# A new order of every engine's steps in a cross-attention kernel, instructions unchanged

## What was changed

Only the numbers of `PLACES` are new; `BASE` and all code stay. Every pattern on every engine gets a new order, so no instruction, operand, buffer or wait is added or removed, apart from where it stands in its engine's program. The diff replaces all entries; this is the core of it that is spoken of below (a pair is the two halves of a weight tile, a row of eight is one number for each chunk or group).

```diff
     "pro": {
-        "x_load C": (-1.753, 5.540),
+        "x_load C": (11.0029813, 15.0718966),
...
-        "x_lo C": (13.190, 13.627, 15.646, 18.300, 19.947, 21.525, 22.520, 22.612),
+        "x_lo C": (15.3824902, 17.7155593, 20.0501712, 22.3870643, 27.0668252, 34.1181912, 36.4811162, 38.8503786),
...
         "w_lo kv": (
-            (-0.011, 13.186),
-            (24.405, 25.436),
...
+            (24.7269447, 29.414015),
+            (31.7661031, 41.2263102),
...
     "first": {
-        "stack": (52.701, 77.364, 82.777, 111.918, 118.414, 153.577, 168.308, 197.908),
+        "stack": (55.9395907, 73.6162757, 83.8592962, 106.0673344, 127.158065, 143.3059603, 166.7201736, 188.2562194),
...
         "w_load q": (
             None,
-            (42.845, 46.949),
-            (52.434, 52.712),
-            (58.529, 60.846),
-            (68.136, 70.358),
...
+            (48.5467138, 52.2693813),
+            (54.104486, 59.5591926),
+            (66.6601928, 70.1510584),
+            (78.7540481, 80.4572869),
...
     "mid": {
-        "v_load": (-11.038, 30.571, 56.573, 87.481, 97.941, 145.501, 150.413, 179.039),
-        "pv": (31.314, 51.805, 83.449, 109.798, 131.278, 159.868, 184.703, 217.027),
+        "v_load": (32.3317137, 35.6637137, 65.2709914, 78.4777398, 89.7246499, 127.5512073, 155.3341714, 188.5843414),
+        "pv": (35.9831884, 54.8554131, 80.2561472, 108.1973524, 132.3158844, 164.0129586, 190.3869989, 215.749834),
```

More of the change, by code:

```diff
@@ L23 @@
     "pro": {
[8 rows of a table removed]
[8 rows of a table added]
         "mm kv": (
[4 rows of a table removed]
[4 rows of a table added]
         ),
         "w_load kv": (
[L39 to L42, removed]
+            (8., 13.8),
+            (17.1020334, 13.0374389),
+            (39.0167876, 44.7841949),
+            (27.1854617, 35.1152251),
         ),
         "w_hi kv": (
[L45 to L48, removed]
+            (13.0365372, 15.7573284),
+            (18.4801152, 21.205112),
+            (48.2704274, 49.5804666),
+            (38.9116447, 44.2907399),
@@ L49 @@
         ),
         "w_lo kv": (
-            (-0.011, 13.186),
-            (24.405, 25.436),
-            (47.052, 48.130),
-            (40.073, 41.150),
-        ),
[L56 to L59, removed]
+            (24.7269447, 29.414015),
+            (31.7661031, 41.2263102),
+            (58.0366168, 62.9039687),
+            (50.7862758, 53.1981504),
+        ),
@@ L60 @@
+        "keep kv": (23.9321599, 29.389461, 56.0010233, 50.8820038),
+        "hi kv": (26.6606503, 32.1169072),
+        "lo kv": (45.992039, 55.6173836),
+        "store kv": (37.0660063, 46.6721171),
         "mm Q": (
-            (30.820, 32.580, 33.042, 33.504, 33.648, 34.428, 37.386, 38.682, 40.965, 41.309, 41.586, 41.629),
+            (32.1043749, 32.9195888, 33.7252513, 34.5214403, 35.3082519, 36.0857974, 36.8542012, 37.6135985, 38.3641328, 39.1059539, 39.8392161, 40.5640765),
         ),
@@ L63 @@
         "w_load Q": (
-            (23.287, 24.722),
+            (19.1279049, 25.1772921),
         ),
         "w_hi Q": (
-            (32.104, 35.773),
+            (25.2964051, 36.199354),
         ),
         "w_lo Q": (
-            (34.630, 38.930),
+            (43.6091746, 48.3891574),
         ),
[L72 to L77, removed]
+        "keep Q": (45.6216479,),
@@ L78 @@
+        "hi Q": (46.9460377,),
+        "lo Q": (60.4702928,),
+        "store Q": (50.4213104,),
+        "v_turn": (None, None, 57.7572669, 56.1887681),
+        "v_store": (None, None, 64.90596, 57.7617293),
     },
@@ L119 @@
+            (90.7121691, 98.8444032, 103.7950045, 108.6367155),
+            (112.7345564, 119.6260663, 124.1809879, 126.9918772),
+            (132.7393603, 142.3760685, 148.0009156, 152.5218427),
+            (157.7621369, 166.2014618, 170.3954884, 174.6361206),
+            (179.8254224, 186.0225527, 193.2207775, 198.6520218),
+            (205.0015976, 210.4836386, 216.062938, 221.795801),
+            (226.7132904, 231.7551685, 236.8945684, 241.0452576),
         ),
         "pv_out": (
-            (88.499, 88.976, 92.985, 94.480),
@@ L138 @@
-        "norm": (101.914, 120.115, 142.741, 168.028, 199.002, 218.942, 239.203, 258.449),
-        "o_store": (102.368, 127.704, 153.588, 176.935, 200.131, 219.621, 240.071, 256.394),
-        "mask": (24.296, 24.711, 21.366, 23.287),
[8 rows of a table removed]
+            (85.425549, 86.2587751, 87.9024879, 91.0570225),
+            (108.4772224, 109.2003814, 112.8444169, 114.3205366),
+            (131.7996253, 132.5537942, 133.3047951, 135.5441146),
+            (155.4967683, 156.1633772, 156.8313612, 160.8692391),
+            (177.3847646, 178.0772508, 181.5530291, 185.0728189),
@@ L149 @@
+        "norm": (105.4102884, 127.9416026, 146.147021, 173.784329, 201.37089, 222.7698484, 240.0054093, 265.3303673),
+        "o_store": (100.8949371, 123.5991596, 145.1088548, 164.9233872, 190.0631334, 208.4676625, 238.5160198, 258.2684794),
+        "mask": (33.1424337, 61.3566558, 29.177552, 31.1599929),
[8 rows of a table added]
         "mm kv": (
[4 rows of a table removed]
[4 rows of a table added]
         ),
         "w_load kv": (
[L156 to L159, removed]
+            (118.2924451, 120.0599262),
+            (130.730396, 134.3139829),
+            (139.7047842, 146.9120303),
+            (150.5184681, 159.5276298),
@@ L198 @@
             None,
-            (49.173, 53.107),
-            (57.894, 64.469),
-            (70.346, 72.139),
-            (79.020, 86.938),
-            (106.881, 109.065),
-            (115.595, 117.656),
-            (125.756, 132.246),
+            (52.1743713, 53.4569086),
+            (54.7289659, 59.7129212),
+            (80.1412734, 81.0544803),
+            (93.3379408, 97.0180127),
+            (107.7579504, 110.6512457),
+            (115.8075306, 118.8153575),
+            (128.7557891, 134.0523753),
         ),
@@ L208 @@
             None,
-            (50.099, 56.183),
-            (57.313, 68.834),
-            (71.861, 72.646),
-            (74.217, 78.560),
-            (98.755, 103.586),
-            (107.060, 122.012),
-            (122.638, 133.081),
-        ),
[4 rows of a table removed]
+            (65.3513108, 67.8048894),
+            (70.2643228, 72.7292001),
+            (80.1479811, 85.1132746),
+            (87.6022696, 90.0935257),
+            (97.574635, 100.0716332),
+            (107.5640624, 112.5588322),
+            (115.0551883, 127.5284867),
+        ),
[4 rows of a table added]
@@ L238 @@
+            (188.6573079, 202.1805692),
+            (206.8703106, 212.4181146),
+            (214.8117479, 224.3523648),
         ),
         "w_lo Q": (
-            (179.350, 184.439),
-            (193.032, 195.551),
-            (210.521, 211.432),
-            (224.028, 227.497),
-        ),
-        "keep Q": (200.399, 218.385, 221.207, 237.841),
-        "hi Q": (200.978, 218.385, 224.816, 242.087),
-        "lo Q": (210.532, 225.976, 238.368, 250.031),
-        "store Q": (203.660, 223.960, 237.553, 246.077),
@@ L249 @@
-        "v_turn": (None, None, 176.087, 203.512),
-        "v_store": (None, None, 176.693, 201.166),
-        "relay": (57.881, 78.267, 90.576, 100.419, 127.852, 136.445, 146.737, 172.661, 172.661, 186.454, 210.854, 214.268),
+            (180.252328, 187.9437917),
+            (195.7163515, 203.573913),
+            (206.2174341, 214.192858),
+            (219.5722541, 227.741454),
+        ),
+        "keep Q": (196.8129692, 215.6107207, 221.9867934, 239.161179),
+        "hi Q": (198.3333569, 220.3985723, 232.7417658, 242.5566764),
@@ L293 @@
+            (38.716771, 43.4182104, 49.059897, 55.7435314),
+            (59.65336, 65.6492243, 74.8902428, 81.0958952),
+            (84.1798452, 93.2188658, 97.1125214, 106.5050041),
+            (111.0289877, 118.012172, 123.0339433, 126.2800772),
+            (136.2735253, 141.4514537, 144.4249064, 158.7311625),
+            (166.6507079, 175.0254688, 179.8720511, 186.9249134),
+            (194.3368373, 199.8315588, 206.5360208, 211.2252458),
         ),
         "pv_out": (
-            (31.447, 34.117, 34.221, 36.304),
@@ L312 @@
-        "norm": (46.885, 77.984, 95.676, 127.971, 150.815, 182.586, 204.682, 233.883),
-        "o_store": (48.704, 74.476, 106.684, 129.161, 151.771, 186.489, 200.854, 224.222),
-        "mask": (-7.635, -2.710, 1.671, -15.257),
[11 rows of a table removed]
+            (32.1625101, 35.0905155, 35.8265038, 36.5633833),
+            (56.3034202, 57.0295858, 58.4852285, 59.217133),
+            (83.9028334, 84.8406372, 88.6263016, 89.5822173),
+            (114.2366626, 115.0575858, 115.8715555, 116.6787735),
+            (134.7076934, 137.5982668, 139.0453771, 139.7703325),
@@ new lines @@
+            (161.8387894, 162.5703402, 169.1116133, 171.9991672),
+            (187.2151599, 187.9463276, 188.6779853, 190.1421861),
+            (214.4294822, 219.6250464, 229.1451039, 229.8291564),
```

(276 more changed lines are left out.)

361 lines of the change are left out of this document (123 added, 238 removed), and 552 rows, old and new, of the table PLACES.

## What the kernel has to compute

```python
# hidden (8,512,1024), context (8,512,1024), mask (8,1,512,512), Wq, Wo (1024,1024), Wk, Wv (1024,256)
q = hidden @ Wq + bq
k = context @ Wk + bk
v = context @ Wv + bv
# q: (b, 8, 4, 512, 32); k, v: (b, 8, 512, 32)
scores = einsum('bkgld,bksd->bkgls', q, k) / sqrt(32) + mask
out = einsum('bkgls,bksd->bkgld', softmax(scores), v)
x = out.reshape(b, l, 1024) @ Wo + bo + hidden
y = (x - mean(x)) * rsqrt(var(x) + 1e-6) * gamma + beta
```

## Where the time went without the edit

| what | value |
| --- | --- |
| median of 3 runs (lowest to highest) | 1672.78 us (1671.54 to 1674.69) |
| profiled execution, span | 1673.9 us |
| TensorE (PE) busy | 1588.6 us, 95% of the span |
| VectorE (DVE) busy | 1448.8 us, 87% |
| ScalarE (ACT) busy | 1372.5 us, 82% |
| GpSimd (POOL) busy | 936.8 us, 56% |
| moved by DMA | 325.52 MB, mean 194 GB/s |

### Its profile

How to read it: one execution, slowest core, us unless ns; L and a number is a source line. 1 busy time by engine, 2 the same in 40 slices (tenths; PEclk the granted TensorE clock), 3 DMA queues, 4 the chain that set the end, 5 groups by cost and what they waited for, 6 DMA issues and landing times. The chain is left out here.

```text
span 1673.9 us, 38272 instructions
## 1 busy us (share of the span) xinstructions
PE 1588.6 (95%) x14048; PEld 1105.9 (66%) x14048; DVE 1448.8 (87%) x2773; ACT 1372.5 (82%) x3186; POOL 936.8 (56%) x731
## 2 busy tenths in 40 slices
PE   4799889999999999999999999999999999999996
PEld 3565556676667766676677676677666777667664
DVE  4599889789888997899978899889998899887986
ACT  4588878769988798878988789887997879896794
POOL 6325524437745477534865359553694547856383
PEclk9899999999999999999999999999999999999998
DMA  9999885467884879748885579857788487885422
GB/s 213 224 240 220 210 223 179 110 175 181 249 245 129 186 190 271 225 117 186 228 266 174 153 177 239 268 165 162 188 253 258 131 186 193 263 263 141 106 89 101
DMA packets 357434, 325.52 MB, mean 194 GB/s; under 512 B 145792, under 2 KB 248192, under 8 KB 357248
## 3 DMA queue, kind: packets, MB, share of 16 engines
q1 hardware_dynamic: 353472, 322.55, 72.6%
q10 hardware_dynamic: 3776, 0.54, 0.3%
HBM read 245.38 MB, written 83.89 MB: 197 GB/s over the span
## 5 line engine op out<-in xcount | busy, mean ns | idle before, releaser
L1881 PE MATMUL bank<-ring_hi,w_sb 128*128 128x512 f32 x2368 | 787.8, 398 | 16.3 <-issue 12.1
L1666 ACT ACTIVATE probs<-probs,shift 128x512 f32<-128x512 f32 x1024 | 730.3, 719 | 44.8 <-DVE shift L1768 44.2
L1768 DVE CUSTOM_DVE_ANT_0 probs<-bank,mask_l 128x512 f32<-128x512 f32 x1024 | 654.6, 678 | 96.5 <-PE bank L1942 81.2
L1551 POOL TENSOR_TENSOR w_sb<-w_raw,w_sb 128x512 fp32r<-128x512 f32 x320 | 413.5, 1299 | 447.2 <-ACT w_sb L1623 446.9
L1784 DVE STREAM_TRANSPOSE turned_p<-probs 128x2048 f32<-128x2048 f32 x256 | 588.3, 2302 | 60.8 <-ACT probs L1666 44.2
L1881 PEld LDWEIGHTS bank<-ring_hi,w_sb 128*128 128x128 f32 x2368 | 444.0, 189 | 138.9 <-issue 38.3
L1881 PE MATMUL bank<-ring_lo,w_sb 128*128 128x512 f32 x1184 | 467.9, 395 | 0.0
L1942 PE MATMUL bank<-k_stack,q_stack 96*128 96x512 f32 x1024 | 354.7, 416 | 18.2 <-DMA q_stack<-q_hi_d 7.1
L1962 PE MATMUL bank<-turned_p,v_all 32*32 32x512 f32 x8192 | 292.7, 604 | 13.0 <-issue 7.0
L1942 PEld LDWEIGHTS bank<-k_stack,q_stack 96*128 96x128 f32 x1024 | 189.6, 191 | 141.4 <-issue 61.3
L1881 PEld LDWEIGHTS bank<-ring_lo,w_sb 128*128 128x128 f32 x1184 | 224.3, 189 | 50.6 <-issue 5.9
(11 more groups left out here) (75 smaller groups left out, 967.2 us busy)
## 6 DMA issues: line engine op xcount, KB each, us to landing
w_raw<-w_d SPq DMA_DIRECT2D x144, 256.0 KB, 3.9
q_stack<-q_hi_d SPq DMA_DIRECT2D x128, 256.0 KB, 4.3
w_raw<-in_L_xattn_Wo_dram SPq DMA_DIRECT2D x128, 256.0 KB, 3.3
q_hi_d<-part_hi SPq DMA_DIRECT2D x64, 256.0 KB, 3.5
q_lo_d<-part SPq DMA_DIRECT2D x64, 256.0 KB, 3.8
q_stack<-q_lo_d SPq DMA_DIRECT2D x64, 256.0 KB, 4.2
v_all<-v_d SPq DMA_DIRECT2D x256, 64.0 KB, 2.8
out_dram<-y_sb SPq DMA_DIRECT2D x32, 512.0 KB, 4.7
```

What stands on the lines that cost most here:

```text
L1551: nc.gpsimd.tensor_tensor(w_sb[:, n % NW, 1, :, :], w_raw[:, n % NW, 1, :, :], w_sb[:, n % NW, 0, :, :].bitcast(F32), ALU.subtract).then_i ...
L1666: nc.scalar.activation(probs[:, st % 2, h, :], probs[:, st % 2, h, :], ACT.Exp, scale=-1.0, bias=shift[:, g % 2, i:i + 1], accum_out=sums[ ...
L1768: nc.vector.tensor_tensor_reduce(out=probs[:, st % 2, h, :], in0=S_ps[h][:, :], in1=mask_l[:, lb, :], scale=-1.0, scalar=HIGHEST, op0=ALU. ...
L1881: mm = nc.tensor.matmul(C[c][:, :], w_sb[:, n_w, (1, 0, 0)[third], d % 4, :], (hi, lo, hi)[third], start=(n == 0), stop=(n == 23))
```

## Expected

TensorE was taken to bound the kernel, busy 1588.6 of 1673.9 us, with at most 85.3 us idle to win back. The terms summed as 1672.8 + 2.6 - 5.5 - 1 = 1668.9, so 1669 us, range 1656 to 1688.

## Timing with the edit

New time over old: 0.987, so faster.

The kernel after takes 1653.24 us (median of 4 runs, 1652.01 to 1656.19) where the kernel before took 1673.74 us beside it (4 runs, 1671.54 to 1679.28): a ratio of 0.987, 95% interval 0.9846 to 0.9893. It is faster by 20.5 us; the forecast was 1669 us.

The account below looks back on a forecast made before the run.

Parts of the forecast that it names:

- the start: Before the first scores: two more GpSimd steps of 1.3 us ahead of the first matmul, 2.6 us worse, mostly surviving.
- idle time alone: Whole kernel: same instructions, so time changes only through TensorE's gaps, old or new; at most 85.3 us to win back.
- 1 us on all middle batches: Middle batches: little left to win, 1 us off for all together; a 205 us stretch holds 3.3 us idle.
- the low clock: First batch: its 5.5 us wait lies where the clock was granted at 0.77; noted without a term of its own.
- the second stack: First batch: the queue issues this load ahead of q4's weights, taking back nearly all of a 5.5 us wait.
- the end: Last 34 us: the chain of last group, norm and layer norm stays, so no change was counted.
- the values' late loads: First group's values of a batch leave just ahead of their matmuls; a landing takes 2.8 us, possibly exposed in six batches.
- the bad case: Strongest way to slower: value landings exposed in six batches add 16.8 us, giving 1689.6 us; chance of slower 0.36.

## Looking back

### Why the prediction was wrong

The forecast was 1669 us (1656 to 1688), faster the likeliest; measured were 1653.24 us against 1673.74. The direction was right and the size was not.

**The main cause.** In batches 0 to 6 the new order holds TensorE up less, with the same matmuls. (The span is cut at the first value matmul of a batch; the start is what comes before batch 0's.) The start got 5.5 us longer, batch 0 7.8 us shorter, batch 1 8.7, batches 2 to 6 11.4, and batch 7 stayed. The five batches 2 to 6, which share one pattern, took 983.3 us for 994.7, 2.3 us less each. A kernel with the old order up to batch 1 and the new one from there on took 983.5 us in them and 1663.82 us in all, for 1674.82 beside it. With the new order only up to batch 1 (and four transfers moved where the old order takes over, without which batch 2 took 208.3 us for 200.5) the kernel took 1669.26 us for 1675.19. So 11.0 us of the gain go with the late half and 5.9 with the early half, start included; the remaining 3.6 lie within the noise of the three ratios.

What held TensorE in batches 2 to 6, by its idle time: two entries before that are gone after, and the whole list after (L1881 is a projection's matmul, L1942 a score's, L1962 one of a value step).

```profile
PE bank L1881 <- issue: 3.9, 5, 0.8
PE bank L1942 <- DVE shift L1768: 2.7, 5, 0.6
```

```profile
PE bank L1962 <- issue: 3.3, 15, 0.3
PE bank L1962 <- ACT yT_sb L1656: 2.0, 5, 0.4
```

The scores' waits for VectorE's maxima are gone, and so is a wait of a projection for ScalarE. The profile names no releaser for the latter; it shrank when ScalarE's output of group 5 alone was moved ahead.

**Failed: the forecast counted idle time alone ("the time can change only through these gaps or through new ones") and put 1 us on all middle batches.** This is the step that missed. The term measured 11.4 us. Even by idle time it was too small, for no reason given: a stretch of 205 us held 3.3 us of it and the five batches 13.0, of which 5.4 went. And the other 6.0 us came out of TensorE's busy time, with no change of the clock. The rows show how: matmuls overlap, so a matmul is recorded as longer than the distance at which matmuls start, and a hold shorter than that difference leaves no idle time. Four successive matmuls of the kernel before at full clock, in order of time (start, us):

```profile
42.10 0.62 PE L1881 MATMUL bank<-ring_hi,w_sb 128*128 128x512 f32 x2
42.55 0.39 PE L1881 MATMUL bank<-ring_lo,w_sb 128*128 128x512 f32 x1
42.78 0.39 PE L1881 MATMUL bank<-ring_hi,w_sb 128*128 128x512 f32 x1
```

Each is recorded with 0.39 us, but they start 0.23 us apart: a wait of 0.15 us on each would still read as busy. So take the distance between the starts of successive steps of TensorE, and as the usual one its 10th percentile for each pair of kinds of step. In batches 2 to 6 the usual distances add up to 944.0 us before and 944.1 after: TensorE's own new sequence is no cheaper. What exceeds them fell from 50.7 to 39.2 us, where idle time had shown 13.0 and 7.6. Scores won 7.6 us of that and projections 5.2, while value steps lost 1.5. For 4.7 us at the scores the last release on record is a maximum of VectorE; for most of the rest none is on record, so whose work came earlier there stays open. The Trainium skill, "Perfetto Trace Analysis", section "Identifying the Most-Contended Engine", says that matmul busy time does not tell how close a kernel is to its limit, because matmuls are pipelined. This trace agrees: the busy share is 95% in both kernels, though 22.3 us went.

**Failed by omission: the clock in batches 0 and 1.** The forecast counted one wait of the start, and noted the low clock beside it, but gave the low clock behind the gaps of the first two batches no term. Before, TensorE had gaps of 1.2 and 1.7 us (for GpSimd), 3.5 us (for ScalarE's output of group 6, which stood behind exponentials: with that output moved ahead 0.56 us were left) and 2.5 us (nothing recorded) there, and the granted clock fell after them; the two batches together spent 21.7 us at the lower level, and 3.6 us in the kernel after. Two matmuls of the kernel before during such a fall:

```profile
237.27 0.63 PE L1881 MATMUL bank<-ring_lo,w_sb 128*128 128x512 f32 x1
237.70 1.05 PE L1881 MATMUL bank<-ring_hi,w_sb 128*128 128x512 f32 x2
```

They start 0.43 us apart where 0.23 is usual, so 18.1 us less at 1.2 GHz are worth, by an estimate from these two distances, about 18.1 x (1 - 0.23/0.43) = 8.4 us, which is most of the 9.4 us by which TensorE's busy time fell in these batches (174.11 + 200.72 before, 170.64 + 194.81 after). The Trainium skill, "TensorE: Matmul & The Clock Gate", section "Part 1: The HAM clock gate", says that the array's default is the lower clock and that activity releases it; the falls behind gaps agree. Not every gap brought one: behind 1.6 us at 177.8 us in the kernel before the clock stayed up. Not all of it is the order's: in batch 1 the old order took 207.6, 205.9, 201.7 and 201.7 us in four kernels (the two long ones have the 2.5 us gap that nothing explains; in the kernel before 6.8 of the 21.7 us stand behind it), the new one 198.9 and 199.2 where the later batches were new too. Batch 0 is firm: 187.7 to 189.5 us in four kernels with its old order (ten of its steps moved in one), 179.9 to 181.8 in four with the new.

**Right sign, wrong mechanism and size: the start, forecast 2.6 us worse because GpSimd makes two more steps before the first matmul.** It got 5.5 us worse, and putting back the old prologue alone made the start 4.2 us shorter (the kernel took 1650.64 us for 1653.24, with intervals that overlap). GpSimd's steps did come later (the first matmul's wait is 19.0 us for 17.1), but this was absorbed: the first query matmul stands at 35.91 us before and 35.96 after. By the trace the loss is in the queue. Its waits in the first 90 us of the kernel after, and the transfers around the longest:

```profile
SPq L1428 <- PE bank L1881: 11.8, 2, 9.9
```

```profile
10.39 3.58 SPq L1428 DMA_DIRECT2D w_raw<-in_L_xattn_Wk_dram  x4
23.92 1.74 SPq L1428 DMA_DIRECT2D w_raw<-in_L_xattn_Wq_dram  x4
25.69 2.02 SPq L1372 DMA_DIRECT2D pv_sb<-in_x_dram  x4
```

The query's first weights now stand ahead of the query input and wait 9.9 us for TensorE to be done with the first half-tile of the weight ring. The input, issued at 13.88 us before, leaves at 25.69; VectorE's turns of it start at 33.64 us for 25.50, TensorE waits 5.4 us in five pieces, the last of these query matmuls starts at 47.78 us for 42.78, and the first scores at 66.14 for 61.43.

**Failed: the second stack (queries and keys of group 1, from DRAM), forecast to take back 5.5 us because its load is issued ahead of the weights of q4.** It is issued ahead of them, but the wait is 6.2 us, as the load is issued at 78.25 us for 73.34. Ahead of it in the queue stands the store of q1's queries, which leaves at 73.46 us for 67.59: it waits for GpSimd's low part of q1, which waits for ScalarE's high part, which stands behind the first exponentials. Before those ScalarE stood idle, as the first scores came late.

```profile
67.52 0.72 ACT L1666 ACTIVATE probs<-probs,shift 128x512 f32<-128x512 f32 x1 [5.76 <-DVE shift L1768]
```

From that store to the stack's load it is 4.79 us for 5.75, since half of q3's weights and the loads of the values now stand between, in place of q4's weights. The forecast looked at one transfer that the load passed, not at the others ahead of it or at what they wait for.

**Right: the end; not come true: the values' late loads.** Batch 7 is 201.7 us for 201.6. The loads that now leave just ahead of their matmuls, put at 16.8 us in the bad case, show in no wait of TensorE. (That case, 1689.6 us, was added to the time before and not to the sum, and lies above the range of 1656 to 1688.)

**Why the gain could not be got by looking at one wait.** With only three waits of batch 0 taken away in the old order (ten steps moved) the kernel took 1674.57 us for 1674.82: the waits came back at VectorE's maxima, 12.1 us for 7.0 in the whole kernel. With only ScalarE's output of group 5 moved ahead in the middle batches these took 997.1 us for 994.7, and the kernel 1679.04 for 1675.19. Neither move gained anything. The new order moves the steps of all engines; which of its moves are needed, or whether those of one engine would do, was not tried.

### What to carry to other kernels

Idle time of a pipelined engine is no bound on what a new order can win: compare the distance between starts of successive matmuls with the usual one (0.23 us here), and count the time at the lower clock behind each gap. When many engines each run in order, a step moved alone may only move the wait: in both tries here it did (1674.57 and 1679.04 us for 1674.82 and 1675.19), while the order made for all engines gained 20.5 us. In a queue that issues in order, ask of every early transfer which buffer it waits for: one that waits holds up all behind it (9.9 us in the start here; and where the new order met the old, loads that waited 2.5 us for a buffer, with the weights behind them landing 2.4 us later than without them, left TensorE a gap of 5.28).

### What was not expected of the hardware

TensorE stopped for 2.5 and 2.9 us with no wait recorded: in the middle of a value step of 128 matmuls before, and between two scores in the kernel after.

```profile
325.96 1.91 PE L1962 MATMUL bank<-turned_p,v_all 32*32 32x512 f32 x4 [2.54 <-issue]
```

```profile
1506.29 0.86 PE L1942 MATMUL bank<-k_stack,q_stack 96*128 96x512 f32 x3 [2.85 <-issue]
```

Both were followed by a fall of the clock, to 332.7 us and to 1511.3 us. The first came in two of four executions that had the old order in batch 1, at the same matmul, and these are longer there by 4.2 to 5.9 us (205.9 and 207.6 us for 201.7). The second stands at the 12931st matmul, and there all eight profiled executions stop, for 1.6 to 2.9 us, whichever order they have in the last batch: it goes with the place in TensorE's program and not with the order. A packet of the instruction queue lies close to each (at 323.6 and 1503.9 us; at the 12931st matmul in all eight), but the kernel has 111 or 112 of them, and most pass without a gap; the cause stays open.
